# Decoder layer with expert rows: the weighted sum of rows moved from VectorE to TensorE

**Trace summary.** How to read it: one execution, slowest core, us unless ns; L and a number is a source line. 1 busy time by engine, 2 the same in 40 slices (tenths; PEclk the granted TensorE clock), 3 DMA queues, 4 the chain that set the end, 5 groups by cost and what they waited for, 6 DMA issues and landing times.

```text
span 1879.8 us, 21590 instructions
## 1 busy us (share of the span) xinstructions
PE 1256.9 (67%) x6480; PEld 935.7 (50%) x6480; DVE 1285.7 (68%) x4727; ACT 531.1 (28%) x700; POOL 639.4 (34%) x658
## 2 busy tenths in 40 slices
PE   2788656988888677878786878678678878720000
PEld 2344434667667456646664665557455746510000
DVE  3443133353764898689869977896898788779666
ACT  1122111432332344224333433432344234400000
POOL 1000000000004444435353434344434444566675
PEclk9799877988888677867786879677877765765555
DMA  7001200000004333434353434335434444455665
GB/s 265 1 0 43 94 0 15 1 4 12 0 0 126 112 112 112 135 107 136 99 153 107 138 103 141 111 112 143 129 100 125 140 122 116 138 170 163 181 197 163
DMA packets 67286, 193.76 MB, mean 103 GB/s; under 512 B 11681, under 2 KB 23297, under 8 KB 66817
## 3 DMA queue, kind: packets, MB, share of 16 engines
q0 software_dynamic: 51536, 169.06, 31.4%
q1 hardware_dynamic: 14384, 19.60, 3.1%
q10 hardware_dynamic: 1280, 4.20, 0.9%
HBM read 187.57 MB, written 1.05 MB: 100 GB/s over the span
## 4 chain that ended last, share of the span: by engine, by line
DVE 42%; PE 29%; DVEq 10%; issue 8%; ACT 5%; POOL 4%; DMA 2%; ACTq 0%; POOLq 0%; SPq 0%
PE ps L777 21%; DVE region L522 9%; DVE acc L542 6%; DVE nmx L652 5%; DVEq L544 5%; PE ps L797 4%; DVEq L408 4%; POOL region L271 4%; PE ps L913 3%; DVE topi L697 2%; ACT T L360 2%; DVE T L689 2%; DVE top L693 2%; DVE besti L697 1%; DVE nwt L432 1%
## 5 line engine op out<-in xcount | busy, mean ns | idle before, releaser
L271 POOL DMA_INDIRECT region<-in_table,experts x640 | 633.7, 990 | 1053.3 <-issue 570.1
L797 PE MATMUL ps<-ident,T 128*128 128x128 f32 x1152 | 219.3, 353 | 250.4 <-ACT T L360 237.6
L777 PEld LDWEIGHTS ps<-vx,T 128*128 128x128 f32 x2048 | 301.5, 232 | 94.8 <-ACT T L365 86.2
L777 PE MATMUL ps<-vx,T 128*128 128x64 f32 x2048 | 311.8, 318 | 13.3 <-ACT T L365 12.6
L797 PEld LDWEIGHTS ps<-ident,T 128*128 128x128 f32 x1152 | 178.0, 185 | 280.7 <-ACT T L360 249.3
L522 DVE CUSTOM_DVE_ANT_0 region<-region,xc 128x256 f32<-128x256 f32 x640 | 233.4, 421 | 46.7 <-DMA region<-in_table,experts 38.3
L360 ACT ACTIVATE T<-ps,nmx 128x1024 f32<-128x1024 f32 x128 | 142.5, 1113 | 395.5 <-DVE nmx L652 395.4
L652 DVE TENSOR_REDUCE nmx<-ps 128x1 f32<-128x1024 f32 x128 | 156.5, 1223 | 100.0 <-PE ps L913 90.2
L913 PE MATMUL ps<-kT,T 64*128 64x512 f32 x512 | 211.1, 915 | 0.0
L365 ACT ACTIVATE T<-ps 128x1024 f32<-128x1024 f32 x128 | 131.0, 1023 | 209.2 <-PE ps L797 209.2
L542 DVE SCALAR_TENSOR_TENSOR acc<-region,hdot,acc 128x256 f32<-128x256 f32 x320 | 156.0, 488 | 24.0 <-issue 0.4
(11 more groups left out here) (176 smaller groups left out, 1550.2 us busy)
## 6 DMA issues: line engine op xcount, KB each, us to landing
region<-in_table,experts POOLq DMA_INDIRECT x640, 3.7
T<-T ACTq DMA_DIRECT2D x16, 256.0 KB, 5.2
w2ox<-in_ctx SPq DMA_DIRECT2D x1, 2048.0 KB, 11.3
region<-in_Wff SPq DMA_DIRECT2D x1, 2048.0 KB, 7.6
vecs<-in_vecs POOLq DMA_DIRECT2D x1, 1152.0 KB, 9.0
T<-in_x SPq DMA_DIRECT2D x1, 1024.0 KB, 5.8
region<-in_WkT SPq DMA_DIRECT2D x1, 1024.0 KB, 13.7
region<-in_WqT SPq DMA_DIRECT2D x1, 1024.0 KB, 11.8
```

The source lines that it names most:

```text
L271: pool.indirect_dma_start(rows[:, slot, :], None, a["table"], bass.IndirectOffsetOnAxis(experts[:, g * TOPK + i:g * TOPK + i + 1], 0)).the ...
L777: ins = pe.matmul(dst, lhsT, rhs, start=(n == 0), stop=(n == len(pairs) - 1))
L797: ins = pe.transpose(ps[:, slot, c * P:(c + 1) * P], src[:, c * P:(c + 1) * P], ident[:])
```

**Timings so far.**

| what | before |
|---|---|
| median time | 1884.15 us |
| the profiled execution's own time | 1881.57 us |
| its span | 1879.8 us |
| TensorE (PE) busy | 1256.9 us, 67% |
| weight loads (PEld) busy | 935.7 us, 50% |
| VectorE (DVE) busy | 1285.7 us, 68% |
| ScalarE (ACT) busy | 531.1 us, 28% |
| GpSimd (POOL) busy | 639.4 us, 34% |
| mean granted TensorE clock | 0.755 of full |
| chain that ended last | DVE 42%, PE 29%, DVEq 10%, issue 8%, ACT 5%, POOL 4% |

**Reference program.**

```python
x = x + encoder(layernorm(x))         # linear attention with softmax kernel features, 16 heads of 64, then ELU FFN
xn, cn = layer_norm(layernorm(x)), layer_norm(ctx)         # x (2,512,256), ctx (2,1024,256)
q, (k, v) = xn @ Wq, split(cn @ Wkv)                       # 16 query heads of 64, one key/value head
attn = softmax(q @ k.T / 8)                                # 1024 keys
x = x + concat_heads(attn @ v) @ Wo + (silu(gate) * h) @ Wff2     # h, gate = xn @ Wff1
y = layernorm(x)
# experts: 8 heads pick 10 of 64x64 rows each, 80 rows of W_down and W_up for every token
vals, idx = product_key_topk(y @ Wqe + bq, K1, K2)
g = gelu(einsum('bsd,bshkd->bshk', y, W_down[idx])) * softmax(vals)
x = x + einsum('bshk,bshkd->bsd', g, W_up[idx])
```

**Change tried.** The 80 weighted adds per tile on VectorE go. VectorE writes ten diagonal 128x128 blocks (identity times the weight of each token) over the used down halves of ten rows in one instruction, and TensorE multiplies each block with its up half and sums the 80 products in a PSUM region; one VectorE instruction adds the residual at the end. Ring slots are given back row by row, and GpSimd gathers as soon as five are free. The product of probabilities and values is transposed: the values are the stationary operand (64 columns), the turned probabilities of two heads move through. So the attention result comes out already turned, and the transposes of the result go; the reciprocals of the softmax sums are brought to the same layout by small matmuls and a ScalarE copy. The product with Wff2 moves from the end of the turn to slot 4, half of that with Wo to slot 10. PSUM, the order of the expert work and of the choosing steps in a turn change; the second batch's key sums wait in DRAM. The diff, cut to its core:

```diff
--- before.py
+++ after.py
-DOTS = (4, 6, 0, 8, 2, 5, 5, 10, 0, 0, 10, 5, 5, 0, 0, 10)
-ADDS = (5, 5, 10, 0, 0, 10, 0, 10, 0, 8, 2, 5, 5, 0, 0, 10)
-FIRST_DOTS, LAST_ADDS = NE - sum(DOTS), NE - sum(ADDS)
-COMMIT_SLOT = 15
+HALF = TOPK // 2
+CHOOSE_SLOTS = (0, 1, 2, 5, 6, 7, 8, 9, 10, 11, 12, 13)
+COMMIT_SLOT = 14
...
-        ksum = sb("ksum", [P, B, INNER])
+        ksum = sb("ksum", [P, INNER])
+        qT_swap = sb("qT_swap", [P, INNER])
+        ksum_later = nc.dram_tensor("ksum_later", (1, INNER), F32, kind="Internal").ap()
...
+        PT = (probsT, probsT_odd)
...
+        pv_out, expert_sum, y_out = ps[:, 1, 0:512], ps[:, 1, 512:512 + D], ps[:, 1, 512 + D:1024]
+        rdn_cols = ps[:, 2, 0:512]
...
+            sp.wait_ge(ksum_saved, 16)
+            sp.wait_ge(qf_ready, TPB)
+            sp.dma_start(ksum[:], ksum_later[0, :].partition_broadcast(P)).then_inc(ksum_in, 16)
+            sp.wait_ge(ksum_in, 16)
+            sp.sem_inc(ksum_ok, 1)
...
-            pool.sem_inc(rows_used, RING // TOPK)
+            pool.sem_inc(rows_used, RING)
             with pool.Fori(0, TILES) as t:
                 pool.wait_ge(experts_ready, t + 1)
                 pool.sem_inc(passed_pool, 1)
                 for g in range(EH):
-                    pool.wait_ge(rows_used, t * EH + (g + 1))
-                    pool.sem_inc(passed_pool, 1)
                     for i in range(TOPK):
                         slot = (g % 2) * TOPK + i
+                        if i % HALF == 0:
+                            pool.wait_ge(rows_used, t * NE + (g * TOPK + i + HALF))
+                            pool.sem_inc(passed_pool, 1)
...
+            def copy_reciprocals(t, half):
+                act.wait_ge(ff_ps, t + 1)
+                act.wait_ge(rT_ps, t * 2 + (half + 1))
+                act.activation(uT[:, half * 512:half * 512 + 512], rdn_cols, ACT.Copy).then_inc(rT_sb, 1)
+
             def turn_of(t, prepare, choosing, gather):
                 for h in range(H):
                     act.wait_ge(s_max, t * H + (h + 1))
@@ -361,22 +373,19 @@
                                    accum_out=den[:, h:h + 1]).then_inc(p_sb, 1)
                     if prepare:
                         before_heads(h, t + 1)
+                    if gather and h % 2 == 0:
+                        gelu(t - LAG, h // 2)
                     act.wait_ge(pT_ps, t * H + (h + 1))
-                    act.activation(probsT, ps[:, 2, :], ACT.Copy).then_inc(pT_sb, 1)
-                    if choosing and h == 9:
+                    act.activation(PT[h % 2], ps[:, 2, :], ACT.Copy).then_inc(pT_sb, 1)
+                    if h == 8:
+                        copy_reciprocals(t, 0)
+                    if choosing and h == 11:
                         softmax_exp(t - 1)
-                    if gather:
-                        for g in heads_after(h):
-                            gelu(t - LAG, g)
                 if prepare:
                     before_heads(H, t + 1)
-                act.wait_ge(oT_ps, t + 1)
-                act.activation(probsT, ps[:, 2, :], ACT.Copy).then_inc(oT_sb, 1)
+                copy_reciprocals(t, 1)
...
                 link(dve.tensor_tensor(wgt[:, span], glu[:, span], pk[:, g, :], ALU.mult))
-
-            def add_row(u, j):
-
-
-                up, weight = rows[:, j % RING, D:2 * D], wgt[:, j:j + 1]
-                if j == 1:
-                    dve.wait_ge(out_free, u + FREE)
-                    dve.tensor_scalar(out_buf[:], up, weight, None, ALU.mult)
-                else:
-                    total = out_buf[:] if j % 2 else acc[:]
-                    dve.scalar_tensor_tensor(out=total, in0=up, scalar=weight, in1=total, op0=ALU.mult, op1=ALU.add)
-                if j % 2:
-                    dve.drain()
-                if j % TOPK == TOPK - 1:
-                    dve.sem_inc(rows_used, 1)
-                if j == NE - 1:
-                    dve.tensor_tensor(out_buf[:], out_buf[:], acc[:], ALU.add).then_inc(tile_done, 1)
-                    dve.wait_ge(tile_done, u + 1)
-                    dve.sem_inc(passed_dve, 1)
+                first = (g % 2) * TOPK
+                dve.tensor_tensor(rows[:, first:first + TOPK, 0:P], ident[:].unsqueeze(1).to_broadcast([P, TOPK, P]),
+                                  wgt[:, span].unsqueeze(2).to_broadcast([P, TOPK, P]), ALU.mult).then_inc(diag_ready, 1)
+
+            def finish_tile(u):
+
+                dve.wait_ge(rows_used, u * NE + (NE + RING))
+                dve.wait_ge(out_free, u + FREE)
+                dve.tensor_tensor(out_buf[:], expert_sum, acc[:], ALU.add).then_inc(tile_done, 1)
+                dve.wait_ge(tile_done, u + 1)
+                dve.sem_inc(sum_free, 1)
...
-                dve.scalar_tensor_tensor(out=uT, in0=pre_b, scalar=0.5, in1=ps[:, 1, :],
+                dve.scalar_tensor_tensor(out=uT[:, 0:512], in0=pre_b[:, 0:512], scalar=0.5, in1=pv_out,
+                                         op0=ALU.mult, op1=ALU.mult)
+                dve.scalar_tensor_tensor(out=uT[:, 512:1024], in0=pre_b[:, 512:1024], scalar=0.5, in1=ps[:, 0, 512:1024],
                                          op0=ALU.mult, op1=ALU.mult).then_inc(u_sb, 1)
...
-                for j in range(first, first + count):
+            def dots_of(u, g):
+                for j in range(g * TOPK, (g + 1) * TOPK):
                     dot(u, j)
-            def adds_of(u, first, count):
-                for j in range(first, first + count):
-                    if j % TOPK == 0:
-                        weigh(u, j // TOPK)
-                    add_row(u, j)
-
             def apply_experts(u, h):
-                adds_of(u, sum(ADDS[:h]), ADDS[h])
-                dots_of(u, FIRST_DOTS + sum(DOTS[:h]), DOTS[h])
+                if h % 2 == 0:
+                    weigh(u, h // 2)
+                elif h < H - 1:
+                    dots_of(u, h // 2 + 1)
+
+            def normalise_heads(t, half):
+
+                dve.wait_ge(pv_ps, t * PAIRS + (half * 4 + 4))
+                dve.wait_ge(rT_sb, t * 2 + (half + 1))
+                span = slice(half * 512, half * 512 + 512)
+                dve.tensor_tensor(uT[:, span], pv_out, uT[:, span], ALU.mult).then_inc(oT_sb, 1)
             def turn_of(t, prepare, choosing, gather):
                 steps = choose(t - 1) if choosing else iter(())
                 for h in range(H):
                     dve.wait_ge(s_ps, t * H + (h + 1))
                     dve.tensor_reduce(nmx[:, h:h + 1], ps[:, 0, :], AX.X, ALU.max, negate=True).then_inc(s_max, 1)
+                    if h == 8:
+                        dve.wait_ge(p_sb, t * H + 8)
+                        dve.reciprocal(rdn[:, 0:8], den[:, 0:8]).then_inc(rdn_ready, 1)
+                    if h == 9:
+                        normalise_heads(t, 0)
                     if prepare:
                         before_heads(h, t + 1)
+                    if h in CHOOSE_SLOTS:
+                        next(steps, None)
+                    if choosing and h == COMMIT_SLOT:
+                        commit_experts()
                     if gather:
                         apply_experts(t - LAG, h)
-                    next(steps, None)
-                    if choosing and h == COMMIT_SLOT:
-                        commit_experts()
                 dve.wait_ge(p_sb, t * H + H)
-                link(dve.reciprocal(rdn[:], den[:]))
-                dve.wait_ge(pv_ps, t * H + H)
-                dve.tensor_tensor(per_head(probs), per_head(ps[:, 1, :]), spread(rdn[:], DH), ALU.mult).then_inc(o_sb, 1)
+                dve.reciprocal(rdn[:, 8:16], den[:, 8:16]).then_inc(rdn_ready, 1)
                 if gather:
-                    adds_of(t - LAG, NE - LAST_ADDS, LAST_ADDS)
+                    finish_tile(t - LAG)
                 if choosing:
                     commit()
+                normalise_heads(t, 1)
                 dve.wait_ge(y_ps, t + 1)
-                link(dve.tensor_tensor(acc_next, ps[:, 0, 0:D], x1, ALU.add))
+                link(dve.tensor_tensor(acc_next, y_out, x1, ALU.add))
                 layer_norm(xc_next, acc_next, 1e-5, signal=xc_ready)
                 if choosing:
-                    dots_of(t - 1, 0, FIRST_DOTS)
+                    dots_of(t - 1, 0)
                 if prepare:
                     dve.tensor_copy(x1, x1_next)
                     into_heads(t + 1)
                 dve.wait_ge(qe_ps, t + 1)
                 dve.tensor_tensor(pre_a[:, 0:EQ].rearrange("p (m n) -> p m n", n=P),
-                                  ps[:, 0, EQ:2 * EQ].rearrange("p (m n) -> p m n", n=P), spread(bqc[:], P),
+                                  ps[:, 0, 0:EQ].rearrange("p (m n) -> p m n", n=P), spread(bqc[:], P),
...
-                columns_by(1, wff1, 0, FC, xnT[:]).then_inc(hid_ps, 1)
-
-            def turn_of(t, b, prepare, b_next):
+                for f in range(FC):
+                    slot, at = (1, f * P) if f < FC // 2 else (0, f * P)
```

(174 more changed lines are left out.)

**After the run.** Change in run time: +3.6%.

The changed kernel takes 1952.26 us (median of 4 runs, 1945.0 to 1957.04) beside 1883.87 us before: a ratio of 1.0362, 95% interval 1.0327 to 1.0397. It is slower, and the forecast was faster.

A forecast was written before the change was run, and what follows sets the result against it. The prediction took TensorE to become the bound in place of VectorE. From 1884 us it took 108 us for six turns, 22 us for the last stretch and 4 us for the first two turns: 1750 us, 1680 to 1825 us in 8 of 10 cases.

The forecast's parts named there:

- VectorE is relieved of the adds: In each steady turn, VectorE loses 79 adds, 38.1 us, and gains eight diagonal builds of 1.6 us each, 13 us in all.
- TensorE takes on 37 us a turn and the value products fall by 11 us: In each steady turn, TensorE gains 160 instructions, 37 us; value products fall from 40.1 to 29 us; 166 us at clock 0.76.
- the step from 166 to 148 us: In each steady turn, TensorE's 166 us of work at a clock of 0.76 become 148 us at 0.85.
- The clock rises with a busier TensorE: In steady turns, TensorE's clock was to rise from 0.76 to 0.85, as it was 0.82 at 84% busy without expert work.
- At about 91% busy a turn takes 162 us: A steady turn takes 162 us with TensorE about 91% busy; six turns with expert work save 18 us each, 108 us.
- The last 190 us would lose 22 us: At the kernel's end, 160 gathers for two tiles at 1.02 us each bound the stretch at about 165 us: 22 us less.
- A few microseconds in the first two turns: The first two turns of the kernel were to give a few microseconds, counted as 4 us in the sum.
- The strongest way to the other side: Clock stays at 0.76, TensorE keeps 40 us idle per turn: turn 206 us, kernel about 2020 us; chance of slower 0.10.

**Why the prediction was wrong.**

The main cause of the slowdown is where the new order gives ring slots back: in the slot just ahead of the dot products that need them. The ten rows of group g+1 go into the ring slots of group g-1. TensorE frees the last five of these in slot 2g, and VectorE wants all ten rows in slot 2g+1. A gather takes 0.95 us and the next starts 0.30 us after its end, and a row takes 3.8 us to land, so VectorE stands in its queue, 23.8 us in a turn against 1.0 us before, and the next head's maximum stands behind it. With those five summed in slot 2g-1 together with the first five, the same instructions one slot earlier, the wait was 3.8 us, the mean turn fell from 193.5 to 175.9 us and the kernel from 1952.26 to 1844.17 us, 1.9% faster than before the change. With the gathers left out in six of eight tiles the turn was 165.7 us, and nearly all of the difference (27.4 of 27.8 us) lay in the slots with those dot products. And the kernel before, given only the new order and no summing on TensorE, went from 1880.27 to 2171.4 us (it gives slots back in tens, later still).

Step by step:

- **VectorE is relieved of the adds: right.** I forecast 148.3 - 38.1 + 13 = 123 us busy in a turn; it was 127.3 us. A diagonal build took 1.49 us (estimate 1.6 us).
- **TensorE takes on 37 us a turn and the value products fall by 11 us: right in kind, and the second was too cautious.** The 160 new instructions took 39.8 us. The value products fell from 40.1 to 15.7 us (forecast 29 us), so I priced them 13 us too high. TensorE's whole sum didn't gain by it: forecast at 148 us for a clock of 0.85, it measured 151.1 us at 0.88, as the step from 166 to 148 us let every product get shorter in proportion to the clock, and they did so far less: from 0.75 to 0.88 the transposes went from 358 to 341 ns, and one group of 128x128 products stayed at 275 ns. My price for the value products went by the columns moved and had no term for their weight loads, which fell from 39.0 to 13.8 us. The Trainium skill, TensorE: Matmul & The Clock Gate, section LDWEIGHTS, says that a weight load takes time by its columns, not by its rows; the trace agrees in direction, with 137 ns for 64 columns and 201 ns for 128 in the same turn, both with 128 rows, while loads of 64 rows and 128 columns took no less (247 ns).
- **The clock rises with a busier TensorE: the number was near by luck, the reason failed.** Forecast 0.85, measured 0.88 (0.75 in the same turn before). But TensorE wasn't busier: 78% of the turn before and 77% after. What raised the clock is not shown.
- **"At about 91% busy a turn takes 162 us": this step failed.** It made the turn out of TensorE's busy time and took for granted that the waits between engines would shrink; the wait for ring slots to be given back and filled again stood in it at nothing, and it measured 23.8 us a turn. TensorE was busy 151 of 197 us, 77%. I had every part of the loop in front of me (the moved release, the ring of 20 slots, the order of VectorE's queue) and didn't lay the slots of one group over the slots of the turn. With the gathers out of the way a turn took 165.7 us, near the 162 us, but by other terms: TensorE was busy for 141 us, 84%, and not for 148 us at 91%.
- **The last 190 us would lose 22 us: wrong by the price of a gather, and by the comparison.** I divided GpSimd's busy time by its count, 1.02 us, and left out the 0.30 us between two gathers. And I held the time of 160 gathers against a stretch of 190 us in which only 125 had run (190 - 165 is 25, besides, and not 22). At 1.25 us, 160 gathers need at least 200 us, and the stretch from the last maximum on stayed at 252.1 us (254.4 us before). In it GpSimd waited 23.5 us for slots from TensorE, and 20.3 us for slots from VectorE's adds before, so most of it went by the gathers' own pace both times.
- **A few microseconds in the first two turns: too low.** They lost 15.3 us; in them no rows are summed, so nothing waits for a slot.
- **The strongest way to the other side** that I named was slower for another reason, a clock stuck at 0.76 with idle time next to maximum and exponential. The clock did rise, and the lockstep came through the ring. The chance of 0.10 for slower was too small for a change of three engines' order of work.

The Trainium skill, DMA: Bandwidth & Descriptors, section Rules for kernel authors, says to issue a DMA early, compute, and wait on its semaphore late. The traces agree: the changed kernel issues late because slots come back late (GpSimd idle 79.3 us a turn behind TensorE), and giving back one slot earlier was worth 17.6 us a turn.

What stays open: what sets the 165.7 us of a turn once the gathers are out of the way. TensorE is busy 141 and VectorE 125 of 168 us there; no run told the two apart: 32 and not 256 columns in the expert products, meant to do so, also lowered the clock, and the turn grew to 169.2 us.

**What to carry to other kernels.**

When work that frees a buffer moves to another engine, write down for one buffer the slot of its release and the slot of its next use, and put refill and landing between them, in time, before summing any busy times; an in-order engine that waits for a refill also holds back all that stands behind it. Price a stream of gathers by the distance of their starts, not by busy time over count. Removing idle time is worth more than removing work of an engine that then waits: moving the same instructions one slot earlier saved 108 us here.

**What the runs showed of the hardware.**

- **Less work on TensorE made a kernel slower.** With 32 and not 256 columns in 160 instructions of a turn, and no gathers in either kernel, the granted clock fell from 0.93 to 0.84, and the kernel took 1793.97 us and not 1766.88 us; the intervals of their ratios to before do not touch. The granted clock of a stretch is a mean of two levels, 1.2 and 2.4 GHz. With gathers, the same edit took the mean clock of the span from 0.852 to 0.779, and there the kernel still got faster, 1952.26 to 1896.14 us.
- **Value products with 64 stationary columns took 15.7 us for 256 instructions, 61 ns each,** little more than half of the 114 ns of products on 128 stationary columns that move the same 128 columns (7.3 us for 64 in the same turn). They alternate between the two halves of the output partitions. That the two halves overlap would explain it; so would their weight loads, 13.8 us for 256 or 54 ns each, beside 7.3 us for 64 or 114 ns each. No run told the two apart.
